# Renumbering the scratch rows of the expert results in a macaron block: partition, chunk, choice, tile

## The chip, the cores and the metric

The kernel runs on one core of a Trainium2 chip. The metric is the device time of one execution in microseconds (us). The profile is taken from one further execution of the same program.

## The reference, cut to what matters

Input and output are 2048 tokens of 128 float32 numbers. Three blocks follow one another, each added to the running sum `x`:

```
x = x + 0.5 * moe(layernorm(x))
x = x + mamba(layernorm(x))
x = x + 0.5 * moe(layernorm(x))

moe(h):    shared = gelu(h @ Wfc_s + bfc_s) @ Wproj_s + bproj_s
           p, e   = top 2 of softmax(h @ Wr), p divided by its sum
           routed = sum over the 2 choices k of
                    p[k] * (gelu(h @ Wfc[e[k]] + bfc[e[k]]) @ Wproj[e[k]] + bproj[e[k]])
           return shared + routed                   # 8 experts, 512 hidden units
mamba(h):  x, z = split(h @ W_in); depthwise convolutions of 4 taps and gelu on both
           delta = softplus(x @ W_xproj[:, :8] @ W_dt + b_dt), B and C from x @ W_xproj
           scan over the tokens, 16 states a channel; y = scan + D * x
           return concat(y, z) @ W_out
```

Each token has two expert results of 128 numbers per mixture block. They come out of the experts in the order of the experts, and are added to the token's row of `x`.

## The kernel before, in words

A tile is 128 tokens on the 128 partitions; there are 16 tiles, in four chunks of four tiles. `xres` holds the running sum as partition, tile, 128 columns. The mixture block runs twice (`ph` 0 and 1), with the mamba block between them.

In a mixture block VectorE picks the two experts of each token and counts out a slot for each (token, choice). GpSimd scatters the 4096 rows by an indirect DMA, 128 rows at a time, to the scratch `slots_dram` (`send`, L451), where each expert has a region of its own. A row carries 128 numbers, an ID and the gate. The ID is made once at the start by an iota (L431): partition * 32 + choice * 16 + tile. It says in which row of the second scratch, `back_dram` (4096 rows of 512 B), the expert's result for this token and choice is to be put.

The experts then take 39 tiles of 128 slots one after the other, in a ring of eight buffers. SyncE issues for each tile the load of its slots (L386) and of its expert's first weights (L375), once the store that used the buffer last has landed (L381). TensorE turns the slots, multiplies, and multiplies again (L1293, L1301, L1316), ScalarE applies the gelu (L626), VectorE copies, adds the bias and multiplies by the gate (L968, L977, L980). GpSimd stores each result tile with an indirect DMA (L475): 128 rows of 512 B, each to the row of `back_dram` that its ID names. Rows that only fill up a tile have an ID past the end and are not written.

When all stores have landed (waits of SyncE at L397; the second time also L399), SyncE issues four reloads, one a chunk (L402). Each brings 512 KB: per partition the four tiles of choice 0 and the four tiles of choice 1, which lie 8 KB apart in `back_dram`, as two runs of 2 KB. VectorE waits for a chunk (L841), adds choice 1 (L845) and choice 0 (L847) to `xres`. In the first block the layernorm of the mamba block follows chunk by chunk in the same loop (L1002 to L1007): L812, L818, L820, L829, L835 on VectorE, L449 on GpSimd, L563 on ScalarE, the transposes L1205 on TensorE. In the second block each chunk's output store follows (L409), and its landing ends the program.

The tile `back_sb`, into which the results are reloaded, holds per partition the choice, the tile and 128 columns. In the mamba block its memory is used again: the half of choice 0 as `u` and `y` (convolution, gelu, skip and output), the half of choice 1 as `delta`. Both are read and written in pieces of 128 x 512, a chunk each.

The order of the work is written out by hand, one program for each engine, with semaphores between them.

Of the kernel before, what the change touches and what calls it, by code (L numbers as in the profile page):

```python
# [13 lines left out]
I32 = mybir.dt.int32  # L14
U32 = mybir.dt.uint32
ALU = mybir.AluOpType
# [34 lines left out]
def macaron(nc, hidden, W_in, W_xproj, W_dt, b_dt, A_log, D_skip, W_out, K_x, b_x, K_z, b_z,  # L51
# [4 lines left out]
    with ExitStack() as ctx:  # L56
# [116 lines left out]
        sp_ln = view(NCH, CH)  # L173
        sp_one = view(NCH, CH)
        sp_err = view(NCH, CH)
        back = sb("back_sb", [P, TOPK, TILES, D])


        u = back[:, 0, :, :].rearrange("p t c -> p (t c)")
        y = u  # L180
        z = rows[:, 1, :, 0:D]
        dt_low = sb("dt_low", [RANK + 1, N])
        delta = back[:, 1, :, :].rearrange("p t c -> p (t c)")
        du_xp = sb("du_xp", [P, N + TAPS - 1])
        xp = du_xp
        du = du_xp[:, 0:N]
# [157 lines left out]
        def _(sp):  # L344
# [20 lines left out]
            def ffn(ph):  # L365
                first_slots = planned(mybir.EngineType.SP, 1, E * REGION - P)

                sp.wait_ge(pad_ok, ph + 1)
                for e in range(E):
                    at = sp.value_load(pad_at[0:1, e:e + 1], min_val=0, max_val=E * REGION - P)  # L370
                    sp.dma_start(slots_dram[bass.ds(at, P), :], pad_rows[:, :]).then_inc(padded, 16)
                def weights(i, r, first):
                    expert = nc.s_assert_within(first >> REGION_BITS, 0, E - 1,
                                                skip_runtime_bounds_check_because="slots number E regions of REGION")
                    sp.dma_start(slot_w[:, r, :], Wfc_b[bass.ds(expert, 1)].rearrange("o c f -> (o c) f")).then_inc(slot_in[r], 16)  # L375

                def load(i, r, k, value):
                    first = value(r)
                    if not known(k) or k:

                        sp.wait_ge(stored[r], 16 * (ph * uses(r) + k))  # L381
                    elif i == 0:

                        sp.wait_ge(sent, 16 * TOPK * TILES * (ph + 1))
                        sp.wait_ge(padded, 16 * E * (ph + 1))
                    sp.dma_start(slot_x[:, r, :], slots_dram[bass.ds(first, P), :]).then_inc(slot_in[r], 16)  # L386
                    if not known(k) or k:
                        weights(i, r, first)


                sp.wait_ge(plan_ok, ph + 1)
                for r, first in enumerate(first_slots(0, SLOTS)):
                    weights(r, r, first)
                in_order(sp, load, first_slots)

                for r in range(SLOTS):
                    sp.wait_ge(stored[r], 16 * uses(r) * (ph + 1))  # L397
                if ph:
                    sp.wait_ge(back_added, NCH)  # L399
                back_rows = back_dram.rearrange("(p k t) c -> p k (t c)", k=TOPK, p=P)  # L400
                for q in range(NCH):
                    sp.dma_start(back[:, :, q * TPC:(q + 1) * TPC, :].rearrange("p k t c -> p k (t c)"),  # L402
                                 back_rows[:, :, q * CH:(q + 1) * CH]).then_inc(back_in[q], 16)

            ffn(0)
            ffn(1)
# [7 lines left out]
        def _(pool):  # L414
# [13 lines left out]
            pool.iota(tile_no[:, :], pattern=[[1, MAX_TILES]], base=0, channel_multiplier=0, allow_small_or_imprecise_dtypes=True)  # L428
            pool.iota(tile_start[:, :], pattern=[[P, TILES]], base=0, channel_multiplier=0, allow_small_or_imprecise_dtypes=True)

            pool.iota(rows[:, :, :, ID].bitcast(I32), pattern=[[TILES, TOPK], [1, TILES]], base=0,  # L431
                      channel_multiplier=TOPK * TILES)
            pool.wait_ge(zeroed, 4)
            pool.affine_select(out=ident[:, :], in_=ident[:, :], compare_op=ALU.not_equal, fill=1.0, base=0,
                               pattern=[[-1, P]], channel_multiplier=1)
# [49 lines left out]
            def mamba():  # L485
# [6 lines left out]
                def add_ln(c):  # L492
                    cs = slice(c * CH, (c + 1) * CH)
                    pool.wait_ge(max_ok, c + 1)
                    pool.wait_ge(ln_ok, c + 1)
                    pool.tensor_tensor(delta[:, cs], delta[:, cs], sp_ln[:, c, :], ALU.add).then_inc(delta_pool, 1)

                def times_u(c):
                    cs = slice(c * CH, (c + 1) * CH)
                    pool.wait_ge(u_ok, c + 1)  # L500
                    pool.wait_ge(delta_pool, c)
                    pool.tensor_tensor(du[:, cs], delta[:, cs], u[:, cs], ALU.mult).then_inc(du_pool, 1)

                def late(c, n):
                    if c == 0 and n in (1, 5, 9):
# [45 lines left out]
        def _(act):  # L551
# [80 lines left out]
            def mamba():  # L632
                def gelu_u(c):
                    act.wait_ge(x_conv, c + 1)
                    nc.scalar.activation(u[:, c * CH:(c + 1) * CH], u[:, c * CH:(c + 1) * CH], ACT.Gelu,
                                         bias=vec[:, B_X:B_X + 1]).then_inc(u_ok, 1)

                def copy_xp(c):
# [89 lines left out]

                def copy_y(c):
                    act.wait_ge(summed, (c + 1) * STATES)  # L730
                    nc.scalar.activation(y[:, c * CH:(c + 1) * CH], bank[SUM_BANK[c % 2]][:, :], ACT.Copy).then_inc(y_ok, 1)

                def late(q, at):
                    if at == 12:
# [8 lines left out]
                def decays(c, n, s):  # L743
                    if c and n == 3:
                        copy_y(c - 1)
                    for q in range(EARLY):
                        late(q, s - STATES * (q + 1))
                    if s >= 2:
                        act.wait_ge(scanned, s - 1)
                    else:  # L750
                        act.wait_ge(max_ok, NCH)
                    if n == 0:
                        act.wait_ge(delta_pool if c else delta_ok, max(c, 1))
                    nc.scalar.activation(bank[DECAY_BANK[s % 2]][:, :], delta[:, c * CH:(c + 1) * CH], ACT.Exp,  # L754
                                         scale=a_neg[:, n:n + 1]).then_inc(decay_ok, 1)
                    act.wait_ge(c_ps, s + 1)
                    if s >= 4:
                        act.wait_ge(seen_ok, s - 3)
                    nc.scalar.activation(c_sb[:, s % 4, :], bank[C_BANK][:, :], ACT.Copy).then_inc(c_copied, 1)  # L759
# [32 lines left out]
        def _(dve):  # L792
# [46 lines left out]
            def add_back(ph, q):  # L839

                dve.wait_ge(back_in[q], 16 * (ph + 1))  # L841
                if q == 0:
                    dve.wait_ge(ys_added, NCH * (ph + 1))
                xq = xres[:, chunk(q), :]
                nc.vector.tensor_tensor(xq, xq, back[:, 1, chunk(q), :], ALU.add).then_inc(paired, 1)  # L845
                dve.wait_ge(paired, NCH * ph + q + 1)
                nc.vector.tensor_tensor(xq, xq, back[:, 0, chunk(q), :], ALU.add).then_inc(back_added, 1)  # L847
                dve.wait_ge(back_added, NCH * ph + q + 1)

            def add_mamba(q):  # L850
# [150 lines left out]
            def mamba():  # L1001
# [9 lines left out]
                def tap(c, k):  # L1011
                    cs = slice(c * CH, (c + 1) * CH)
                    taken = xp[:, c * CH + k:c * CH + k + CH]
                    if k == 0:
                        dve.wait_ge(xp_ok, min(c + 2, NCH))
                        ins = nc.vector.tensor_scalar(u[:, cs], taken, taps_x[:, 0:1], None, ALU.mult)
                    else:
                        dve.wait_ge(taps_done, tapped[c, k - 1])
                        ins = nc.vector.scalar_tensor_tensor(u[:, cs], taken, taps_x[:, k:k + 1], u[:, cs], ALU.mult, ALU.add)
                    if k == TAPS - 1:  # L1020
                        ins.then_inc(x_conv, 1)
                    else:
# [27 lines left out]

                def max_err(c):
                    dve.wait_ge(err_ok, c + 1)
                    nc.vector.scalar_tensor_tensor(delta[:, c * CH:(c + 1) * CH], bank[V_BANK[c]][:, :], 0.0, sp_err[:, c, :],
                                                   ALU.max, ALU.add).then_inc(max_ok, 1)

                def ln_sum(c):
                    cs = slice(c * CH, (c + 1) * CH)
                    dve.wait_ge(max_ok, c + 1)
                    dve.wait_ge(ln_ok, c + 1)
                    nc.vector.tensor_tensor(delta[:, cs], delta[:, cs], sp_ln[:, c, :], ALU.add).then_inc(delta_ok, 1)  # L1060

                def times_u(c):
                    cs = slice(c * CH, (c + 1) * CH)
                    dve.wait_ge(u_ok, c + 1)
                    dve.wait_ge(delta_ok, c + 1)
                    nc.vector.tensor_tensor(du[:, cs], delta[:, cs], u[:, cs], ALU.mult).then_inc(du_ok, 1)

                convolve_x(0)
                convolve_x(1)
# [123 lines left out]
        def _(pe):  # L1193
# [135 lines left out]
            def mamba():  # L1329
# [18 lines left out]
                def x4(c):  # L1348
                    pe.wait_ge(u_ok, c + 1)
                    if c >= 2:  # L1350
                        pe.wait_ge(low_ok, c - 1)
                        pe.wait_ge(rest_ok, c - 1)
                    nc.tensor.matmul(bank[4 + c % 2][0:96 + RANK, :], w_x4[:, :], u[:, c * CH:(c + 1) * CH],
                                     start=True, stop=True).then_inc(x4_ps, 1)

                def v(c):
# [49 lines left out]
                def skip(c):  # L1406
                    if c >= 2:
                        pe.wait_ge(xT_ok, NCH * 2 + c - 1)
                    nc.tensor.matmul(bank[SUM_BANK[c % 2]][:, :], skip_diag[:, :], u[:, c * CH:(c + 1) * CH],
                                     start=True, stop=False)  # L1410

                def add_state(s):
# [7 lines left out]
                def output(q):  # L1420
                    pe.wait_ge(y_ok, q + 1)
                    for t in range(q * TPC, (q + 1) * TPC):
                        o = bank[SUM_BANK[q % 2]][:, (t % TPC) * P:(t % TPC + 1) * P]
                        nc.tensor.matmul(o, z[:, t, :], w_out[:, 1, :], start=True, stop=False)
                        ins = nc.tensor.matmul(o, y[:, t * P:(t + 1) * P], w_out[:, 0, :], start=False, stop=True)
                    ins.then_inc(o_ps, 1)

                def late(q, at):
# [93 lines left out]
```

## Time and profile before

| | us |
|---|---|
| median of three runs | 468.43 (468.13 to 470.91) |
| the profiled execution | 468.8 |
| its span, from the first to the last instruction | 467.0 |
| busy in the span: TensorE matmul | 376.9 |
| busy: VectorE | 296.1 |
| busy: GpSimd | 253.3 |
| busy: ScalarE | 243.7 |

The profiled execution took 1.8 us more than its span, and 0.4 us more than the median. PE is TensorE's matmul, PEld its weight load, DVE VectorE, ACT ScalarE, POOL GpSimd, SP SyncE; a name with q (SPq) is the engine's instruction queue. The span falls into the routing and shared expert (to about 62 us), the first experts (to about 148 us), the mamba block (to about 335 us), and the second mixture block. L numbers are lines of the kernel before.

### The profile page before, as it was taken

The numbers are of one execution on the slowest core, as the hardware profiler recorded it, in microseconds if no ns is written. First come the engines' busy times: TensorE is split into PE (matmuls) and PEld (weight loads), VectorE is DVE, ScalarE is ACT, GpSimd is POOL, SyncE is SP. The second block draws the span as 40 slices with busy tenths as digits, with TensorE's granted clock in tenths as the row PEclk, the third lists the DMA queues.
The fourth block names the chain that finished last, engine by engine and source line by source line (L and its number), as shares of the span: only waits on it lengthen the run. The fifth ranks groups of instructions, "written<-read, shape, count | busy, mean of one in ns | idle before, by whom it ended". The sixth has DMA issues, their size and how long they took to land. (4 is left out here: it accounts for less than half of the span.)

```text
span 467.0 us, 8452 instructions
## 1 busy us (share of the span) xinstructions
PE 376.9 (81%) x2255; PEld 267.4 (57%) x2256; DVE 296.1 (63%) x836; ACT 243.7 (52%) x579; POOL 253.3 (54%) x256
## 2 busy tenths in 40 slices
PE   2889849999993199797978968977899799999940
PEld 2737649999992042232333423432467799899940
DVE  6769104444441868699999999999665144444424
ACT  3343216555552267976767646755644165565520
POOL 5578724455553300479866657887757044554540
PEclk9989959999998579979999997999999899999985
DMA  8613623676752300000000000000014536676708
GB/s 241 191 59 105 216 63 103 181 214 182 202 168 55 140 0 0 0 1 1 0 1 1 1 0 12 19 17 13 23 47 141 190 88 192 188 204 183 204 15 262
DMA packets 38914, 45.82 MB, mean 98 GB/s; under 512 B 6194, under 2 KB 23368, under 8 KB 38880
## 3 DMA queue, kind: packets, MB, share of 16 engines
q1 hardware_dynamic: 34192, 36.94, 28.2%
q0 software_dynamic: 4544, 8.47, 5.1%
q8 instruction: 15, 0.25, 0.2%
q14 instruction: 19, 0.16, 0.1%
q10 hardware_dynamic: 144, 0.00, 0.0%
HBM read 34.82 MB, written 11.49 MB: 99 GB/s over the span
## 5 line engine op out<-in xcount | busy, mean ns | idle before, releaser
L626 ACT ACTIVATE place<-bank,place 128x128 f32<-128x128 f32 x312 | 89.2, 369 | 90.6 <-PE bank L1301 90.6
L475 POOL DMA_INDIRECT back<-slot_y,slot_x x78 | 76.5, 981 | 98.1 <-DVE slot_y L980 83.9
L524 POOL TENSOR_TENSOR place<-place 128x512 f32<-128x512 f32 x64 | 81.1, 1279 | 31.2 <-DVE place L1134 30.1
L1301 PE MATMUL bank<-place 128*128 128x128 f32 x624 | 85.6, 283 | 0.0
L1316 PE MATMUL bank<-wproj,place 128*128 x624 | 84.0, 278 | 0.9 <-ACT place L626 0.9
L1134 DVE TENSOR_TENSOR_SCAN place<-bank,place 128x512 f32<-128x512 f32 x64 | 80.5, 1259 | 0.3 <-ACT bank L754 0.3
L1301 PEld LDWEIGHTS bank<-place 128*128 128x128 f32 x624 | 78.9, 199 | 0.4 <-DVE place L968 0.2
L457 POOL DMA_INDIRECT slots<-rows,slot x64 | 65.8, 1029 | 24.0 <-issue 16.5
L1417 PE MATMUL bank<-place,ident 128*128 128x512 f32 x128 | 70.7, 634 | 9.5 <-POOL place L524 9.3
L1316 PEld LDWEIGHTS bank<-wproj,place 128*128 128x128 f32 x624 | 75.8, 192 | 2.8 <-issue 2.2
L977 DVE TENSOR_TENSOR slot_y<-bank,b_out 128x128 f32<-128x128 f32 x78 | 22.8, 292 | 58.6 <-PE bank L1316 58.6
L754 ACT ACTIVATE bank<-back_sb,a_neg 128x512 f32<-128x512 f32 x64 | 44.0, 688 | 18.0 <-DVE place L1134 17.8
L759 ACT ACTIVATE place<-bank 128x512 f32<-128x512 f32 x64 | 38.0, 594 | 24.7 <-PE bank L1403 22.7
L968 DVE COPY place<-bank 128x128 f32<-128x128 f32 x78 | 22.8, 292 | 39.6 <-PE bank L1293 39.4
L1091 DVE TENSOR_TENSOR place<-du_xp,bank 128x512 f32<-128x512 f32 x64 | 42.6, 667 | 2.5 <-PE bank L1396 2.4
L1396 PE MATMUL bank<-parts,pick 96*128 96x512 bf16 x64 | 25.5, 401 | 15.6 <-DVE place L1091 12.7
L595 ACT ACTIVATE place<-bank,vec 128x512 f32<-128x512 f32 x32 | 22.0, 687 | 29.9 <-PE bank L1228 27.2
L1417 PEld LDWEIGHTS bank<-place,ident 128*128 128x128 f32 x128 | 22.3, 196 | 26.1 <-POOL place L524 20.3
L1228 PE MATMUL bank<-xT,wfc_s 128*128 128x512 f32 x64 | 34.4, 659 | 0.0
L1205 PE MATMUL bank<-ident,rows 128*128 128x128 f32 x48 | 10.8, 366 | 28.8 <-ACT rows L563 28.2
L1293 PE MATMUL bank<-ident,slot_x 128*128 128x128 f32 x78 | 22.1, 284 | 12.3 <-DMA slot_x<-slots 10.5
L1259 PEld LDWEIGHTS bank<-wproj,place 128*128 128x128 f32 x256 | 29.7, 192 | 2.8 <-issue 2.8
(147 smaller groups left out, 438.6 us busy)
## 6 DMA issues: line engine op xcount, KB each, us to landing
place<-in_L_ffn_Wfc_b_dram SPq DMA_DIRECT2D x78, 258.0 KB, 3.6
slot_x<-slots SPq DMA_DIRECT2D x78, 65.0 KB, 2.7
back_sb<-back SPq DMA_DIRECT2D x8, 512.0 KB, 6.4
back<-slot_y,slot_x POOLq DMA_INDIRECT x78, 3.4
slots<-pad_rows SPq DMA_DIRECT2D x16, 65.0 KB, 1.9
xres<-_attn_hidden_states_dram SPq DMA_DIRECT2D x4, 256.0 KB, 3.9
slots<-rows,slot POOLq DMA_INDIRECT x64
out_dram<-xres SPq DMA_DIRECT2D x4, 256.0 KB, 2.4
```

Source lines behind the costliest of these rows:

```text
L457: pool.indirect_dma_start(out=slots_dram[:, :], out_offset=bass.IndirectOffsetOnAxis(ap=slot[:, k, t:t + 1], axis=0), in_=rows[:, k, t, :] ...
L475: pool.indirect_dma_start(out=back_dram[:, :], out_offset=bass.IndirectOffsetOnAxis(ap=slot_x[:, r, ID:ID + 1].bitcast(I32), axis=0), in_= ...
L524: pool.tensor_tensor(seen[:, s % 4, :], state[:, n, :], c_sb[:, s % 4, :], ALU.mult).then_inc(seen_ok, 1)
L626: ins = nc.scalar.activation(slot_h[:, r % NEAR, h, :], bank[FC_BANK[r % NEAR]][:, h * P:(h + 1) * P], ACT.Gelu_apprx_tanh, bias=slot_w[:, ...
L754: nc.scalar.activation(bank[DECAY_BANK[s % 2]][:, :], delta[:, c * CH:(c + 1) * CH], ACT.Exp, scale=a_neg[:, n:n + 1]).then_inc(decay_ok, 1)
L759: nc.scalar.activation(c_sb[:, s % 4, :], bank[C_BANK][:, :], ACT.Copy).then_inc(c_copied, 1)
L1091: nc.vector.tensor_tensor(drive[:, s % 4, :], du[:, c * CH:(c + 1) * CH], bank[B_BANK[s % 2]][:, :], ALU.mult).then_inc(driven, 1)
L1134: nc.vector.tensor_tensor_scan(state[:, n, :], bank[DECAY_BANK[s % 2]][:, :], drive[:, s % 4, :], state[:, n, CH - 1:CH] if c else 0.0, AL ...
L1228: nc.tensor.matmul(bank[k % 2][:, :], wfc_s[:, k * P:(k + 1) * P], xT[:, LEFT + q * CH:LEFT + (q + 1) * CH], start=True, stop=True).then_i ...
L1301: ins = nc.tensor.matmul(bank[FC_BANK[r % NEAR]][:, h * P:(h + 1) * P], slot_w[:, r, h * P:(h + 1) * P], slot_xT[:, r % NEAR, :], start=Tr ...
L1316: ins = nc.tensor.matmul(bank[4 + r % NEAR][:, 0:D], slot_h[:, r % NEAR, h, :], wproj[:, bass.ds(expert * KH + h, 1), :].rearrange("p o c ...
L1417: nc.tensor.matmul(bank[SUM_BANK[c % 2]][:, :], ident[:, :], seen[:, s % 4, :], start=False, stop=(n == STATES - 1)).then_inc(summed, 1)
```

## The change: what it does

The ID of a result becomes partition * 32 + chunk * 8 + choice * 4 + tile within the chunk. So a chunk's eight rows of a partition (two choices, four tiles) are one run of 4 KB in `back_dram`, and the reload of a chunk is one run per partition instead of two. The tile `back_sb` takes the same order: partition, chunk, choice, 512 columns. The iota is made by two instructions instead of one. All readers and writers of `back_sb`, `u`, `y` and `delta` get the new place of their piece; a piece is as before 512 numbers in a row per partition.

```diff
-        back = sb("back_sb", [P, TOPK, TILES, D])
+        back = sb("back_sb", [P, NCH, TOPK, CH])
-        u = back[:, 0, :, :].rearrange("p t c -> p (t c)")
+        u = back[:, :, 0, :]
-        delta = back[:, 1, :, :].rearrange("p t c -> p (t c)")
+        delta = back[:, :, 1, :]
...
-                back_rows = back_dram.rearrange("(p k t) c -> p k (t c)", k=TOPK, p=P)
+                back_rows = back_dram.rearrange("(p q r) c -> p q (r c)", q=NCH, p=P)
                 for q in range(NCH):
-                    sp.dma_start(back[:, :, q * TPC:(q + 1) * TPC, :].rearrange("p k t c -> p k (t c)"),
-                                 back_rows[:, :, q * CH:(q + 1) * CH]).then_inc(back_in[q], 16)
+                    sp.dma_start(back[:, q, :, :].rearrange("p k c -> p (k c)"), back_rows[:, q, :]).then_inc(back_in[q], 16)
...
-            pool.iota(rows[:, :, :, ID].bitcast(I32), pattern=[[TILES, TOPK], [1, TILES]], base=0,
-                      channel_multiplier=TOPK * TILES)
+            for k in range(TOPK):
+                pool.iota(rows[:, k, :, ID].bitcast(I32).rearrange("p (q t) -> p q t", t=TPC), pattern=[[TOPK * TPC, NCH], [1, TPC]],
+                          base=k * TPC, channel_multiplier=TOPK * TILES)
...
-                nc.vector.tensor_tensor(xq, xq, back[:, 1, chunk(q), :], ALU.add).then_inc(paired, 1)
+                nc.vector.tensor_tensor(xq, xq, back[:, q, 1, :].rearrange("p (t c) -> p t c", c=D), ALU.add).then_inc(paired, 1)
...
-                nc.vector.tensor_tensor(xq, xq, back[:, 0, chunk(q), :], ALU.add).then_inc(back_added, 1)
+                nc.vector.tensor_tensor(xq, xq, back[:, q, 0, :].rearrange("p (t c) -> p t c", c=D), ALU.add).then_inc(back_added, 1)
...
-                    nc.scalar.activation(bank[DECAY_BANK[s % 2]][:, :], delta[:, c * CH:(c + 1) * CH], ACT.Exp,
+                    nc.scalar.activation(bank[DECAY_BANK[s % 2]][:, :], delta[:, c, :], ACT.Exp,
                                          scale=a_neg[:, n:n + 1]).then_inc(decay_ok, 1)
```

The other lines of the diff change `u[:, c * CH:(c + 1) * CH]` to `u[:, c, :]`, and `y` and `delta` likewise, in the convolution, the gelu, the softplus, the products and the output (L496, L502, L635, L731, L1016, L1019, L1053, L1060, L1066, L1353, L1409, L1425).

## Rows read from the trace of the kernel before

**Rows 1.** Waits of VectorE, 140 to 170 us, then 440 to 467: total, times, longest.
```profile
DVE xres L845 <- DMA back_sb<-back: 7.9, 1, 7.9
...
DVE xres L845 <- DMA back_sb<-back: 8.2, 2, 7.9
```

**Rows 2.** Chain of work that ended last, 440 to 467 us: start, duration, what.
```profile
451.12 2.11 DMA back<-slot_y,slot_x
...
453.44 0.59 SPq L402
...
454.07 5.79 DMA back_sb<-back
...
459.95 0.70 DVE xres L845
...
463.58 0.69 DVE xres L847
```

**Rows 3.** Instructions in order of time, 138 to 172 us: start, duration, [idle before].
```profile
147.99 2.58 SPq L402 DMA_DIRECT2D back_sb<-back  x4
152.89 0.69 DVE L845 TENSOR_TENSOR xres<-xres,back_sb 128x512 f32<-128x512 f32 x1 [7.92 <-DMA back_sb<-back]
...
155.74 0.68 DVE L845 TENSOR_TENSOR xres<-xres,back_sb 128x512 f32<-128x512 f32 x1
```

**Rows 4.** Lines L402, L354, L375: duration ns min/median/max; first reloads' landing; L375's landing.
```profile
L402 SPq DMA_DIRECT2D back_sb<-back x8: 586/612/625, 148.0 to 455.4; - x8
...
DMA to landing us min/median/max: 4.9/4.9/4.9
...
DMA to landing us min/median/max: 4.8/4.8/4.8
...
L354 SPq DMA_DIRECT2D b_out<-in_L_ffn_bproj_dram x1: 430/430/430, 12.4 to 12.4; - x1
...
L375 SPq DMA_DIRECT2D place<-in_L_ffn_Wfc_b_dram x78: 332/333/1148, 44.3 to 439.9; - x78
...
DMA to landing us min/median/max: 2.8/3.6/5.4
```

**Rows 5.** Windows: us; PE, PEld, DVE, ACT, POOL busy; PEclk, DMA share, GB/s.
```profile
149.20:149.70 0.50, 0.00 (x0) 0.00 (x0) 0.00 (x0) 0.00 (x0) 0.00 (x0) 0.50 0.43 61
...
151.20:151.70 0.50, 0.00 (x0) 0.00 (x0) 0.00 (x0) 0.00 (x0) 0.00 (x0) 0.50 0.86 193
...
459.00:460.00 1.00, 0.00 (x0) 0.00 (x0) 0.72 (x2) 0.00 (x0) 0.00 (x0) 0.50 1.03 397
...
3.00:4.00 1.00, 0.00 (x0) 0.00 (x0) 0.00 (x0) 0.00 (x0) 0.52 (x4) 1.00 1.09 328
```

**Rows 6.** DMA packets, MB, share of 16 engines: 149 to 152, 153 to 157, 15 to 16 us.
```profile
q1 hardware_dynamic: 259, 0.51, 71.7%
...
q1 hardware_dynamic: 673, 1.28, 88.5%
...
DMA packets 115, 0.33 MB, mean 333 GB/s; under 512 B 8, under 2 KB 35, under 8 KB 115
```

**Rows 7.** Line L475, 60 to 150 us, then 380 to 452: landing of the stores.
```profile
DMA to landing us min/median/max: 2.1/3.4/4.5
...
DMA to landing us min/median/max: 2.1/3.4/4.7
```

**Rows 8.** Lines L845, L847, L754: duration ns min/median/max, first and last start.
```profile
L845 DVE TENSOR_TENSOR xres<-xres,back_sb x8: 681/692/693, 152.9 to 462.9; 128x512 f32<-128x512 f32 x8
L847 DVE TENSOR_TENSOR xres<-xres,back_sb x8: 691/691/693, 153.6 to 463.6; 128x512 f32<-128x512 f32 x8
...
L754 ACT ACTIVATE bank<-back_sb,a_neg x64: 671/687/696, 199.4 to 324.1; 128x512 f32<-128x512 f32 x64
```

**Rows 9.** Instructions in order of time, 0 to 28 us, GpSimd.
```profile
2.14 0.18 POOL L431 IOTA rows<- 128x32 int32 x1
...
5.71 1.04 POOL L449 TENSOR_TENSOR rstd<-std,minus_half 128x4 f32<-128x4 f32 x1 [1.84 <-DVE std L820]
```

More of the change, by code:

```diff
@@ L495, in add_ln @@
                     pool.wait_ge(ln_ok, c + 1)
-                    pool.tensor_tensor(delta[:, cs], delta[:, cs], sp_ln[:, c, :], ALU.add).then_inc(delta_pool, 1)
+                    pool.tensor_tensor(delta[:, c, :], delta[:, c, :], sp_ln[:, c, :], ALU.add).then_inc(delta_pool, 1)
                 def times_u(c):
@@ L501, in times_u @@
                     pool.wait_ge(delta_pool, c)
-                    pool.tensor_tensor(du[:, cs], delta[:, cs], u[:, cs], ALU.mult).then_inc(du_pool, 1)
+                    pool.tensor_tensor(du[:, cs], delta[:, c, :], u[:, c, :], ALU.mult).then_inc(du_pool, 1)
                 def late(c, n):
@@ L634, in gelu_u @@
                     act.wait_ge(x_conv, c + 1)
-                    nc.scalar.activation(u[:, c * CH:(c + 1) * CH], u[:, c * CH:(c + 1) * CH], ACT.Gelu,
+                    nc.scalar.activation(u[:, c, :], u[:, c, :], ACT.Gelu,
                                          bias=vec[:, B_X:B_X + 1]).then_inc(u_ok, 1)
@@ L730, in copy_y @@
                     act.wait_ge(summed, (c + 1) * STATES)
-                    nc.scalar.activation(y[:, c * CH:(c + 1) * CH], bank[SUM_BANK[c % 2]][:, :], ACT.Copy).then_inc(y_ok, 1)
+                    nc.scalar.activation(y[:, c, :], bank[SUM_BANK[c % 2]][:, :], ACT.Copy).then_inc(y_ok, 1)
                 def late(q, at):
@@ L1015, in tap @@
                         dve.wait_ge(xp_ok, min(c + 2, NCH))
-                        ins = nc.vector.tensor_scalar(u[:, cs], taken, taps_x[:, 0:1], None, ALU.mult)
+                        ins = nc.vector.tensor_scalar(u[:, c, :], taken, taps_x[:, 0:1], None, ALU.mult)
                     else:
                         dve.wait_ge(taps_done, tapped[c, k - 1])
-                        ins = nc.vector.scalar_tensor_tensor(u[:, cs], taken, taps_x[:, k:k + 1], u[:, cs], ALU.mult, ALU.add)
+                        ins = nc.vector.scalar_tensor_tensor(u[:, c, :], taken, taps_x[:, k:k + 1], u[:, c, :], ALU.mult, ALU.add)
                     if k == TAPS - 1:
@@ L1052, in max_err @@
                     dve.wait_ge(err_ok, c + 1)
-                    nc.vector.scalar_tensor_tensor(delta[:, c * CH:(c + 1) * CH], bank[V_BANK[c]][:, :], 0.0, sp_err[:, c, :],
+                    nc.vector.scalar_tensor_tensor(delta[:, c, :], bank[V_BANK[c]][:, :], 0.0, sp_err[:, c, :],
                                                    ALU.max, ALU.add).then_inc(max_ok, 1)
@@ L1059, in ln_sum @@
                     dve.wait_ge(ln_ok, c + 1)
-                    nc.vector.tensor_tensor(delta[:, cs], delta[:, cs], sp_ln[:, c, :], ALU.add).then_inc(delta_ok, 1)
+                    nc.vector.tensor_tensor(delta[:, c, :], delta[:, c, :], sp_ln[:, c, :], ALU.add).then_inc(delta_ok, 1)
                 def times_u(c):
@@ L1065, in times_u @@
                     dve.wait_ge(delta_ok, c + 1)
-                    nc.vector.tensor_tensor(du[:, cs], delta[:, cs], u[:, cs], ALU.mult).then_inc(du_ok, 1)
+                    nc.vector.tensor_tensor(du[:, cs], delta[:, c, :], u[:, c, :], ALU.mult).then_inc(du_ok, 1)
                 convolve_x(0)
@@ L1352, in x4 @@
                         pe.wait_ge(rest_ok, c - 1)
-                    nc.tensor.matmul(bank[4 + c % 2][0:96 + RANK, :], w_x4[:, :], u[:, c * CH:(c + 1) * CH],
+                    nc.tensor.matmul(bank[4 + c % 2][0:96 + RANK, :], w_x4[:, :], u[:, c, :],
                                      start=True, stop=True).then_inc(x4_ps, 1)
@@ L1408, in skip @@
                         pe.wait_ge(xT_ok, NCH * 2 + c - 1)
-                    nc.tensor.matmul(bank[SUM_BANK[c % 2]][:, :], skip_diag[:, :], u[:, c * CH:(c + 1) * CH],
+                    nc.tensor.matmul(bank[SUM_BANK[c % 2]][:, :], skip_diag[:, :], u[:, c, :],
                                      start=True, stop=False)
@@ L1424, in output @@
                         nc.tensor.matmul(o, z[:, t, :], w_out[:, 1, :], start=True, stop=False)
-                        ins = nc.tensor.matmul(o, y[:, t * P:(t + 1) * P], w_out[:, 0, :], start=False, stop=True)
+                        ins = nc.tensor.matmul(o, y[:, t // TPC, (t % TPC) * P:(t % TPC + 1) * P], w_out[:, 0, :], start=False, stop=True)
                     ins.then_inc(o_ps, 1)
```

## The prediction

> **What bounds the kernel now.** No engine bounds the whole span, so the question is where the span waits for the operation that changes, the reload of the expert results. I read four views for that. First the waits of VectorE, around the end of each mixture block [rows 1]: in the first block it waits 7.9 us for a reload, in the second 8.2 us in two waits, 16.1 us in all, and each of these ends with the landing of `back_sb`. Second the chain that ended last [rows 2]: the last store of a result tile lands (2.11 us), SyncE issues the first reload at 453.44 us and the second at 454.07, the second lands 5.79 us after its issue, then six adds of 0.70 us run without a gap and the output store ends the program. Third the order of time after the first block [rows 3]: TensorE, ScalarE and GpSimd have no work there, VectorE starts at 152.89 us when the first chunk lands, and from then the layernorm, the transposes and the whole mamba block hang on it. So the reload lies openly on the path twice, and a gain in its first chunk is a gain in the span. Fourth, what such a wait is made of [rows 4]: a reload's issue holds SyncE's queue for 0.612 us (median of eight), and the first chunk lands 4.9 and 4.8 us after its issue began. The rest of the 7.9 us is the last store's landing and SyncE's own steps, and these the change leaves alone. All that it could ever touch is 2 x 4.85 = 9.7 us, 2.1% of the time.
>
> **The change, part by part.**
>
> *Issue.* One run per partition makes a plainer pattern. Loads of one run per partition took 0.430 us to issue (L354, 4 KB per partition) and 0.332 us (L375), against 0.612 us of the reload [rows 4]. I take 0.430, the row with the same shape: the first chunk's data starts 0.18 us earlier in each block, the second's 0.36. Bounds: 0 (the length comes of something else) to 0.612 - 0.332 = 0.28 us. Nothing queued behind is hurt; SyncE has only the next reloads there.
>
> *Transfer.* The reload's rate is low when it begins and high when it ends: 61 GB/s at 149.2 us, 193 GB/s two us later with the DMA engines 0.86 busy, and 397 GB/s in the second block's late stretch [rows 5]. The packets say it in time per packet [rows 6]. From 149 to 152 us, 259 packets of 2 KB took 0.717 x 16 engines x 3 us / 259 = 133 ns each; from 153 to 157, 0.885 x 16 x 4 / 673 = 84 ns. So an early packet costs 49 ns more than a late one. Chunk 0 is 256 packets, 16 on each of 16 engines: 16 x 49 ns = 0.78 us. If that extra is paid once per packet, half the packets save half of it, 0.39 us in each block. If it is paid per byte, they save nothing; if the longer runs remove it, 0.78 us. I take 0.39, the middle, since the same 2 KB packet has both prices and so the extra is a delay around the packet rather than its bytes. That a packet can be longer than 2 KB at all, another row of the same group shows: at 15 to 16 us 80 packets of at least 2 KB carry at least 0.33 - 35 x 0.002 = 0.26 MB, 3.2 KB each.
>
> The Trainium skill ("DMA: Bandwidth & Descriptors", Specifications) says that a transfer reaches line rate from 512 B on, which speaks against this term: 2 KB runs would have nothing to gain. The trace agrees for a load that reads whole tiles in a row: its 512 B packets ran at 328 GB/s from 3 to 4 us [rows 5]; it does not for the first 3 us of the reload. By this rule the transfer term is 0, and the sum is that of the second case below.
>
> *The second chunk in the second block.* VectorE waits for it 0.3 us, 8.2 less 7.9 [rows 1]. The first landed at 453.44 + 4.8 = 458.24, the second at 459.86, 1.62 us later; with 0.18 us less issue between them it is 1.44, which is what two adds take (0.70 + 0.02 + 0.70 and a gap). I take 0.25 us off, bounds 0 to 0.3. In the first block there is no such term: between two chunks' adds lie 155.74 - 152.89 = 2.85 us of VectorE work [rows 3], more than the 1.6 us or so of a chunk.
>
> *What is late next.* In the first block VectorE works without a gap after its first add, so the shift runs on through it. In the second, the chain is chunk 0, eight adds, one store; later chunks have landed before their turn, and the store is the same.
>
> *The stores.* Each result row of 512 B goes to another place in the scratch; a partition's rows still lie 16 KB apart. Three landings of stores lie on the chain of the second block, and I count as many in the first. The two blocks route differently and so write different places, yet their landings are 2.1/3.4/4.5 and 2.1/3.4/4.7 us [rows 7]: the place hardly matters. I take 0, with 0.2 us for each of six landings as bound both ways, 1.2 us.
>
> *The engines.* Every operand of `back_sb` stays 512 numbers in a row. L845 reads the half of choice 1 and L847 that of choice 0, 8 KB apart, at 692 and 691 ns; the 64 decays that read all four places of `delta` lie between 671 and 696 ns [rows 8]. I take 0; moving these pieces by some KB has no price in these rows. The additional iota costs at most another 0.18 us on GpSimd at 2.14 us; GpSimd then idles 1.84 us before L449 [rows 9], which covers it. Without that cover it would cost those 0.18 us.
>
> **The sum.** 2 x (0.18 + 0.39) + 0.25 = 1.39 us faster. The profiled execution took 468.8 us (span 467.0 and 1.8 around it), so it would take 467.4; it stood 0.4 above the median, and from the median of 468.43 the time is 467.0 us.
>
> **The rivals.** *Only the issue gets shorter.* The packets' early price goes by bytes, or the 4 KB runs are cut in two again, so that in this part the change doesn't do what it says. For it: the reload ends at 397 GB/s with 2 KB packets, so these are no bar by themselves. Against it: 133 against 84 ns. Gain 2 x 0.18 + 0.25 = 0.6 us: 467.8 us.
>
> *The slow start goes away.* The quickest 258 KB load, one run per partition, landed in 2.8 us [rows 4]; the other 254 KB at 397 GB/s are 0.65 us more, so a chunk could land in 3.45 us instead of 4.85. Gain 2 x 1.4 + 0.3 = 3.1 us: 465.3 us. Against it: those loads read one closed stretch, the reload reads 128 stretches 16 KB apart.
>
> *Slower: a chunk comes from too narrow a part of the scratch.* Chunk 0 then reads one window of 4 KB in every 16 KB, where it read two of 2 KB, 8 KB apart. If memory banks follow the address bits that are now fixed, fewer of them serve a chunk. For it: the rate rises as the other chunks, with other windows, come into flight [rows 5]. Against it: the share of the addresses is a quarter in both kernels. At half the rate, the 512 KB at some 200 GB/s (2.6 us) take 2.6 us longer; less 0.18 us of issue this is 2.4 us a block, in the second block the same for the whole chain: 473.3 us. It decides as soon as chunk 0 lands later than 4.85 us after its issue. The Trainium skill ("DMA: Bandwidth & Descriptors", Latency and other measured facts) tells of copies whose rows lie large powers of two apart and that lose half their rate; the pitch there is 512 KiB or more, here 16 KB in both kernels, and no run here shows such a loss.
>
> **How the numbers follow.** Chances: the forecast 0.52, only the issue 0.28, slow start gone 0.08, narrow window 0.12 (from a slight loss to its full price). What a measurement of this kernel can tell from no change is about 1%, 4.7 us. The upper bounds give 2 x (0.28 + 0.78) + 0.3 = 2.4 us and with the stores 3.6, down to 464.8, which is also near the case of the vanished start; both together are rare, so I set the low end at 465.2. The high end takes the second case with the stores against it, 467.8 + 1.2 = 469.0, and the light half of the narrow window: 469.6. Faster by over 1% needs the vanished start and the stores together, 0.03; slower by over 1% needs the full narrow window or more, 0.05; within 1%, 0.92.
>
> **What would show it.** Issue: L402's duration near 0.43 us. Packets: half as many in the reload, of 4 KB. Transfer: the first chunks landing about 4.3 us after issue, and VectorE's first wait near 7.4 us in both blocks; at 4.7 the second case holds, at 3.5 the third, over 4.9 the narrow window. Second chunk: one wait instead of two at the end. Stores: median 3.4 us as before. What would make it wrong is a landing of stores that moves, since they lie on the path six times, or any group outside the reload whose mean changes.

## The result and the profile after

The changed kernel took 465.53 us (median of 10, 462.94 to 467.24) against 468.28 us before (10 runs). The ratio is 0.9927, 95% interval 0.9902 to 0.9953, that is 3.4 us less (the medians lie 2.75 us apart, the means 3.4). Three later comparisons of the same two kernels, on three different chips, gave 0.9985 (0.9956 to 1.0014), 0.9984 (0.9959 to 1.0009) and 0.9945 (0.9910 to 0.9980). The mean of the four is 0.996, 1.9 us.

The waits of VectorE for the reload, around the first and the second block, against [rows 1]:

```profile
DVE xres L845 <- DMA back_sb<-back: 6.9, 1, 6.9
...
DVE xres L845 <- DMA back_sb<-back: 7.1, 1, 7.1
```

16.1 us of waiting became 14.1 (14.0 by the rounded rows), and the second wait of the second block, 0.28 us, is gone. The chain that ended last, against [rows 2]:

```profile
447.83 2.12 DMA back<-slot_y,slot_x
...
450.16 4.01 DMA back_sb<-back
...
454.20 0.70 DVE xres L845
...
459.28 0.69 DVE xres L847
```

It now goes through the first chunk's landing instead of the second's, and then through eight adds without a gap. The reload's line, with the landing of the first reload of each block, against [rows 4]; then its packets in the 3 us that begin 1 us after the first issue, against the first of [rows 6]; then the landings of the stores in the two blocks, against [rows 7]:

```profile
L402 SPq DMA_DIRECT2D back_sb<-back x8: 331/430/433, 146.8 to 451.5; - x8
...
DMA to landing us min/median/max: 3.9/3.9/3.9
...
DMA to landing us min/median/max: 4.0/4.0/4.0
...
q1 hardware_dynamic: 227, 0.86, 88.9%
...
DMA to landing us min/median/max: 2.1/3.3/4.2
...
DMA to landing us min/median/max: 2.1/3.1/3.8
```

Issue and landing fell. The packets are 4 KB: 0.889 x 16 x 3 / 227 = 188 ns each, 94 ns for 2 KB where it was 133.

The profiled span fell by 4.3 us, more than the reload explains. In order of time, each piece from one row of the timeline to the next (first transpose of the experts, last store, first add), before and after:

| stretch | before | after | difference |
|---|---|---|---|
| start to the experts | 64.87 | 65.16 | +0.3 |
| experts, first block | 80.86 | 79.35 | -1.5 |
| last store to first add | 7.16 | 6.17 | -1.0 |
| to the experts of the second block | 216.20 | 215.93 | -0.3 |
| experts, second block | 82.03 | 81.22 | -0.8 |
| last store to first add | 7.13 | 6.37 | -0.8 |
| wait for the second chunk | 0.28 | 0 | -0.3 |

So the reload gives 2.0 us, and the two stretches of the experts, in which only the places of the stores differ, 2.3 us.

### The profile page after: what moved, and what is told of

It reads as the page before. It is cut to its first block and busy times, and to the rows that moved or that the text cites. A ratio compares the mean times of both kernels' runs of the same rounds, so it can differ in the third digit from the quotient of the medians.

```text
span 462.7 us, 8453 instructions
## 1 busy us (share of the span) xinstructions
PE 375.4 (81%) x2255; PEld 267.4 (58%) x2256; DVE 295.8 (64%) x836; ACT 243.2 (53%) x579; POOL 253.3 (55%) x257
## 5 line engine op out<-in xcount | busy, mean ns | idle before, releaser
L475 POOL DMA_INDIRECT back<-slot_y,slot_x x78 | 76.5, 980 | 95.8 <-DVE slot_y L980 77.0
L524 POOL TENSOR_TENSOR place<-place 128x512 f32<-128x512 f32 x64 | 80.9, 1273 | 31.1 <-DVE place L1134 30.1
L1134 DVE TENSOR_TENSOR_SCAN place<-bank,place 128x512 f32<-128x512 f32 x64 | 80.4, 1257 | 0.3 <-ACT bank L754 0.3
L754 ACT ACTIVATE bank<-back_sb,a_neg 128x512 f32<-128x512 f32 x64 | 44.0, 688 | 18.1 <-DVE place L1134 17.8
```

The costliest lines, as they stand in the source:

```text
L475: pool.indirect_dma_start(out=back_dram[:, :], out_offset=bass.IndirectOffsetOnAxis(ap=slot_x[:, r, ID:ID + 1].bitcast(I32), axis=0), in_= ...
L524: pool.tensor_tensor(seen[:, s % 4, :], state[:, n, :], c_sb[:, s % 4, :], ALU.mult).then_inc(seen_ok, 1)
L1134: nc.vector.tensor_tensor_scan(state[:, n, :], bank[DECAY_BANK[s % 2]][:, :], drive[:, s % 4, :], state[:, n, CH - 1:CH] if c else 0.0, AL ...
```

## Experiments: is it the length of the run?

The forecast's reason (A) was that fewer packets save a delay that each pays. The rival (B) was that bytes that lie close together are read faster, whatever the packet. The first edit takes the new places of the rows (with the iota of the changed kernel), but leaves the tile in its old order, so that a partition's 4 KB arrive as two packets:

```diff
-                back_rows = back_dram.rearrange("(p k t) c -> p k (t c)", k=TOPK, p=P)
+                back_rows = back_dram.rearrange("(p q k t) c -> p q k (t c)", q=NCH, k=TOPK, p=P)
...
-                                 back_rows[:, :, q * CH:(q + 1) * CH]).then_inc(back_in[q], 16)
+                                 back_rows[:, q, :, :]).then_inc(back_in[q], 16)
```

> The rows lie in the scratch as in the changed kernel (a chunk's eight rows of a partition together), but the tile keeps the old order, so each partition's 4 KB arrive as two packets of 2 KB. Theory A (the extra time of an early packet is paid per packet, so it is their number that counts; the places of rows do nothing, to the stores neither): first chunk lands 4.8 to 4.9 us after its issue as before, issue near 0.6 us, stores' median 3.4 us, time as before, 468.3 within 0.2%. Theory B (neighbouring bytes are read faster and rows that lie closer are stored faster, the packet's length does nothing): first landing about 4.2 us (3.6 of transfer as in the changed kernel and 0.6 of issue), stores' median 3.1 to 3.3, time near 466.

Its reload line, all landings, and the packets of the same 3 us as above:

```profile
L402 SPq DMA_DIRECT2D back_sb<-back x8: 382/468/470, 147.9 to 453.5; - x8
DMA to landing us min/median/max: 4.0/5.4/6.6
...
q1 hardware_dynamic: 401, 0.79, 86.4%
```

The packets are 2 KB, and cost 0.864 x 16 x 3 / 401 = 103 ns instead of 133; the first chunks land 4.0 and 4.1 us after issue. A has fallen: the early price was not the packet's. Ratio 0.9964 (0.9935 to 0.9992). Of B's numbers the transfer held (3.6 us after the issue). The issue, too, was short, and the stores' medians were 3.4 and 3.5 us, as A had them: the closer places do not show in the stores.

The mirror image keeps the old places (and the old iota) and takes the new tile. Against the changed kernel:

```diff
-                back_rows = back_dram.rearrange("(p q r) c -> p q (r c)", q=NCH, p=P)
+                back_rows = back_dram.rearrange("(p k t) c -> p k (t c)", k=TOPK, p=P)
...
-                    sp.dma_start(back[:, q, :, :].rearrange("p k c -> p (k c)"), back_rows[:, q, :]).then_inc(back_in[q], 16)
+                    sp.dma_start(back[:, q, :, :], back_rows[:, :, q * CH:(q + 1) * CH]).then_inc(back_in[q], 16)
```

> The rows lie in the scratch as before (two runs of 2 KB, 8 KB apart), the tile has the new order. Both theories: packets of 2 KB, first landing 4.8 to 4.9 us, stores' median 3.4, time as before within 0.2%. If it is as fast as the changed kernel, the order of the tile in the engines' memory is the cause and both theories fall.

```profile
L402 SPq DMA_DIRECT2D back_sb<-back x8: 585/612/624, 148.4 to 455.3; - x8
...
DMA to landing us min/median/max: 4.7/4.7/4.7
...
DMA to landing us min/median/max: 4.8/4.8/4.8
```

As expected, issue and first landings are those of before; ratio 1.0002 (0.9974 to 1.0030). The tile's order is not the cause.

## Experiments: what is bad about the old places?

Four edits of the numbering, each profiled once. Four runs of 1 KB, 4 KB apart:

> A chunk's 4 KB of a partition lie in four runs of 1 KB, 4 KB apart; the tile is that of the changed kernel. Theory B1 (what counts is whether a partition's bytes are one run in the scratch): worse than before, first landing over 5.0 us from its issue. Theory B2 (what counts is how far the bytes lie apart; four runs over 12 KB are spread wider than two over 8 KB): also over 5.0 us. Theory P (the 128 streams that start 16 KB apart slow one another, and the second run adds another such set): about 5 us or more. If the landing stays at 4.8 or falls, all three are wrong and only the merged 4 KB is special.

Two runs of 2 KB, 4 KB apart (choice base 8, chunk pair 16):

> Two runs of 2 KB per partition, 4 KB apart instead of 8 KB; everything else as in the changed kernel. B1: as before, first landing 4.7 to 4.9 us, issue 0.61 us. B2: between, 4.3 to 4.6 us. P: 4.7 to 4.9 us.

The kernel before with a block of 36 rows a partition instead of 32 (the size of the scratch, its view and the bound of the stores follow):

```diff
+PITCH = 36
...
-                      channel_multiplier=TOPK * TILES)
+                      channel_multiplier=PITCH)
```

> The kernel before, its two runs 8 KB apart, but a partition's block in the scratch is 18 KB long instead of 16 KB (four rows of each are never used), so that neighbouring partitions are not a power of two apart. P: the slow start goes, first landing 4.2 us or less with an issue of 0.6 us. B1 and B2: 4.7 to 4.9 us as before. Stores: if their landing hangs on a 16 KB pitch, the median falls below 3.3 us.

And the scratch in the order of tiles:

> The scratch in the order chunk, choice, tile, partition: a chunk is one closed stretch of 512 KB, but each partition's share of it comes in eight runs of 512 B, 64 KB apart. B1: by far the worst, first landing over 5.5 us. B2: the same, over 5.5 us. If it is the stretch as a whole that must be closed (over all partitions) and not a partition's share: 4.2 us or less. Stores: a tile's rows then lie within some 128 KB instead of 2 MB; if their closeness counts, the stores' median falls below 3.1 us, else 3.3 to 3.5 us.

The reload lines with all landings, in the order 4 KB apart, blocks of 18 KB, 1 KB runs, tile order:

```profile
L402 SPq DMA_DIRECT2D back_sb<-back x8: 382/467/472, 147.5 to 455.3; - x8
DMA to landing us min/median/max: 3.8/5.1/6.4
```
```profile
L403 SPq DMA_DIRECT2D back_sb<-back x8: 382/466/471, 145.4 to 452.3; - x8
DMA to landing us min/median/max: 3.9/5.2/6.4
```
```profile
L402 SPq DMA_DIRECT2D back_sb<-back x8: 585/628/632, 149.1 to 455.5; - x8
DMA to landing us min/median/max: 4.3/7.2/8.3
```
```profile
L402 SPq DMA_DIRECT2D back_sb<-back x8: 383/994/1447, 147.0 to 454.3; - x8
DMA to landing us min/median/max: 3.9/5.5/6.0
```

Nearly every expectation missed. Only two landings came as a theory wanted: P's at 18 KB, though with a short issue, and that of the closed stretch in the order of tiles. Runs 4 KB apart are as quick as one run (3.9 and 3.8 us); so are runs 8 KB apart, once a block is 18 KB long (3.9 and 4.0); runs of 512 B land the first chunk in 4.0 and 3.9 us. Runs of 1 KB land the first chunk in 4.5 and 4.3 us, and the later ones late. So neither the run's length nor a partition's closeness sorts these kernels, and B falls in both its forms. P falls with the runs 4 KB apart, whose partitions start 16 KB apart as before. For the stores, the tile order gave medians of 3.3 and 2.9 us, too mixed to say that places matter to them.

One thing sorts these kernels: the issue takes 0.59 to 0.63 us where the reload is slow (before, the mirror image, 1 KB runs) and 0.33 to 0.47 where it is quick with at most two runs a partition. The listing of the compiled program shows what differs. In the kernel before, the distance of two partitions (4096 numbers) is just twice that of two runs (2048), and the compiler has folded both into one walk of 256 (each pair is a step, counted in float32 numbers, and how often it is taken):

```
before    out=back_sb [[4096,128],[2048,2],[1,512]]  in=back [[2048,256],[1,1],[1,512]]
changed   out=back_sb [[4096,128],[1,1024]]          in=back [[4096,128],[1,1024]]
18 KB     out=back_sb [[4096,128],[2048,2],[1,512]]  in=back [[4608,128],[2048,2],[1,512]]
```

The 1 KB runs are folded to a walk of 512. But with the fold goes another trait: all the runs of such a chunk start evenly a power of two apart. Two theories, then: M, the folded walk, which no longer agrees with the tile's 128 x 2; U, the even places. Two more edits part them. One DMA per choice leaves every row in its old place, but has nothing to fold:

```diff
-                    sp.dma_start(back[:, :, q * TPC:(q + 1) * TPC, :].rearrange("p k t c -> p k (t c)"),
-                                 back_rows[:, :, q * CH:(q + 1) * CH]).then_inc(back_in[q], 16)
+                    for k in range(TOPK):
+                        sp.dma_start(back[:, k, q * TPC:(q + 1) * TPC, :].rearrange("p t c -> p (t c)"),
+                                     back_rows[:, k, q * CH:(q + 1) * CH]).then_inc(back_in[q], 16)
...
-                dve.wait_ge(back_in[q], 16 * (ph + 1))
+                dve.wait_ge(back_in[q], 16 * TOPK * (ph + 1))
```

> The kernel before with every row in its old place, but each chunk's reload issued as two DMAs, one per choice, each of one run of 2 KB per partition. Theory M (in the kernel before the compiled reload walks the scratch as 256 runs evenly 8 KB apart, on the other side the tile as 128 x 2 runs; this uneven pair makes the issue long and the start slow, and neither places nor lengths matter): each issue 0.33 to 0.43 us, both halves of chunk 0 landed by 4.3 us after the first issue, rate of 350 GB/s within 2 us of the first data. Theory U (starts that lie evenly a power of two apart are read slowly): same bytes at the same places, so landing at 4.8 us or more.

And 18 rows for the 16 of a choice keep the fold (256 runs 9 KB apart) without a power of two; the two unused rows are 1 KB after each choice, not 2 KB as the expectation has it:

> The kernel before with 2 KB of unused rows after each choice's 16 rows: the 256 runs of a chunk lie evenly 9 KB apart, so that the compiled reload again walks them as 256 x 512 against 128 x 2 x 512, but no distance is a power of two. M: as before, issue 0.61 us, first landing 4.6 to 4.9 us. U: first landing 4.2 us or less.

Two rates of the reload, 1 and 3 us after the first issue began, at 9 KB and then with blocks of 18 KB (us, busy times, clock, DMA share, GB/s):

```profile
148.13:148.63 0.50, 0.00 (x0) 0.00 (x0) 0.00 (x0) 0.00 (x0) 0.00 (x0) 0.50 0.09 16
...
150.13:150.63 0.50, 0.00 (x0) 0.00 (x0) 0.00 (x0) 0.00 (x0) 0.00 (x0) 0.50 1.08 393
```
```profile
146.45:146.95 0.50, 0.00 (x0) 0.00 (x0) 0.00 (x0) 0.00 (x0) 0.00 (x0) 0.50 0.73 102
...
148.45:148.95 0.50, 0.00 (x0) 0.00 (x0) 0.00 (x0) 0.00 (x0) 0.00 (x0) 0.50 1.05 406
```

At 9 KB the issue is 0.586 to 0.625 us, and the first bytes move 1.3 to 1.4 us after it began, where at 18 KB they move after 1.0; then the rate is soon high. The first chunks land at 4.3 us in both blocks. Before, the rate was 193 GB/s at about the second of these points [rows 5]. Both theories are half right: with the pitch moved from 8 to 9 KB, the fold kept, 4.85 becomes 4.3, and without the fold, at 18 KB, 3.9 to 4.0. With one DMA per choice the issue (0.33 to 0.43 us) and the first chunk (both halves there after 4.03 us) came as M had it, and U's 4.8 us did not; but M's rate of 350 GB/s did not come either, 332 was followed by 197. This run shows U by itself once it has a partner that differs in the places alone, the same DMAs with blocks of 18 KB:

> One DMA per choice as in the earlier run, each 128 x 512 on both sides, with the partition's block 18 KB long: the same DMAs, only the places differ. U: the rate reaches 380 GB/s within 2.5 us of the first data (it stayed under 330 for 3.5 us with 16 KB), and the second block's waits for chunks 1 and 2 (0.58 and 1.08 us there) go. Against U: the rate and the waits stay.

First issue of the reload and first add in the first block; old places, then 18 KB:

```profile
L403 SPq DMA_DIRECT2D back_sb<-back x16: 331/432/432, 147.5 to 455.5; - x16
...
151.49 0.69 DVE L846 TENSOR_TENSOR xres<-xres,back_sb 128x512 f32<-128x512 f32 x1 [7.07 <-DMA back_sb<-back]
```
```profile
L404 SPq DMA_DIRECT2D back_sb<-back x16: 331/432/432, 147.9 to 457.3; - x16
...
151.26 0.69 DVE L847 TENSOR_TENSOR xres<-xres,back_sb 128x512 f32<-128x512 f32 x1 [6.34 <-DMA back_sb<-back]
```

From 147.46 to 151.49 it is 4.03 us, from 147.95 to 151.26 3.31, and in the second block 4.05 and 3.37: the places alone are worth 0.7 us. U's other numbers missed: the waits for later chunks in the second block (0.58 and 1.08 us) shrank to one of 1.25 and did not go, and the rate touched 389 GB/s and fell back. What the additional DMAs cost there is open.

That places count is shown, then; that the power of two is what is bad about them is not. In the changed kernel and with runs 4 KB apart the partitions start evenly 16 KB apart, a power of two as well, and their first chunks land in 3.8 to 4.1 us. Another trait sorts all these kernels: how much of each 8 KB of the scratch the runs of one chunk cover. It is a quarter where the reload is slow (before, the mirror image, 1 KB runs, old places with one DMA per choice), half in the changed kernel and with runs 4 KB apart, and all of it at 9 KB, at 18 KB and in the order of tiles. This was worked out from the numberings after the runs, and no run tests it by itself.

Timed, the 18 KB blocks, that is the kernel before without either cause and with its 2 KB runs:

> The kernel before with blocks of 18 KB, timed: numbering, tile and 2 KB runs as before, but neither the 256-run walk nor the even power of two. M and U together: as fast as the changed kernel, ratio within 0.2% of it, so that the longer run is worth nothing by itself.

Ratio 0.9970 (0.9938 to 1.0001), the changed kernel beside it 0.9945 (0.9910 to 0.9980). First landings were 3.7 and 3.8 us, and VectorE waited 6.8 and 6.9 us, no longer than in the changed kernel. The difference of 0.25% is a little over what was expected, and each ratio lies in the other's interval. The longer run is worth nothing that shows here.

## Experiments: the surplus of the first comparison, and a faster version

> The changed kernel unchanged, on the same chip as the others. First landing 3.9 to 4.0 us, time 0.5 to 0.9% under the kernel before. Theory A with chance in the stores: the stretch from the experts' first matmul to the last store differs from 79.4 us (first block) and its stores' median from 3.1 to 3.3 by as much as before and after differ. Theory B: that stretch is again about 79.4 us against 80.9 before, stores' median 3.1 to 3.3.

> The kernel before, looked at a second time, to see how far its own expert stretches move. Theory B and any steady effect of the stores' places: 80.9 us from the first matmul of the first block's experts to its last store again, within 0.3, stores' median 3.4. If chance makes the difference: another length, by 1 us or more.

> The changed kernel a third time, beside the try and the kernel before. By the reload alone (waits of VectorE 0.8 to 1.1 us shorter in each block) the ratio is 0.995 to 0.997; the two measured so far were 0.9927 and 0.9985.

> The changed kernel, timed a fourth time. If the reload is all that the change moves (waits of VectorE 2 us shorter in total), the ratio to the kernel before is 0.995 to 0.998; if the surplus of the first measurement (0.9927) is steady, 0.992 to 0.994.

The ratios stand at the top: the second and third lie above what was expected of them, and the fourth lies between its two ranges. The stretch from the experts' first transpose to the last store (us), in six profiled executions:

| kernel | first block | second block |
|---|---|---|
| before | 80.9 | 82.0 |
| before, again | 81.1 | 80.4 |
| changed | 79.4 | 81.2 |
| changed, 2nd | 80.9 | 81.0 |
| changed, 3rd | 81.2 | 82.9 |
| changed, 4th | 80.3 | 81.3 |

Mean before 81.0 and 81.2, changed 80.4 and 81.6. The stretches move by up to 2 us between executions of one kernel, and not with the change. Nor do the stores' landings: medians of 3.2 to 3.6 us in the three repeats of the changed kernel, 3.3 to 3.6 in the two executions of the kernel before. The reload, on the other hand, is nearly the same in each: VectorE waits 14.1 to 14.2 us in the four executions of the changed kernel, 16.1 and 15.7 before. The 15.7 is without a wait for the second chunk, whose add came only 0.07 us late:

```profile
456.59 0.69 DVE L845 TENSOR_TENSOR xres<-xres,back_sb 128x512 f32<-128x512 f32 x1 [7.84 <-DMA back_sb<-back]
457.32 0.69 DVE L847 TENSOR_TENSOR xres<-xres,back_sb 128x512 f32<-128x512 f32 x1
458.11 0.69 DVE L845 TENSOR_TENSOR xres<-xres,back_sb 128x512 f32<-128x512 f32 x1
```

So 1.5 to 2 us is the steady gain, and the rest of the first comparison's 3.4 us came back in none of the profiles. Why one comparison gives 0.9927 and another 0.9985, whose intervals just fail to meet, is open.

Two tries at a faster version reload and add chunk 0 in halves (the adds and the iota, not shown, follow):

```diff
-                for q in range(NCH):
+                for h in range(2):
+                    sp.dma_start(back[:, 0, h, :], back_rows[:, 0, h * CH:(h + 1) * CH]).then_inc(half_in[h], 16)
+                for q in range(1, NCH):
```

> A try at a faster version: the changed kernel with chunk 0 reloaded and added in two halves of two tiles (256 KB each, one run of 2 KB per partition, with their own semaphores); chunks 1 to 3 as changed. The first half lands 3.3 to 3.6 us after its issue instead of 3.95, VectorE's first wait is some 0.5 us shorter in each block, and the second half comes before its turn; the shorter adds cost VectorE 0.1 us more. So 0.6 to 0.9 us under the changed kernel, 0.15 to 0.2%, if the reload's start is still on the path. If the landing hardly falls, it is a fixed delay and not the chunk's size that makes up the 3.95 us, and the time is that of the changed kernel.

> Chunk 0 in halves as in the try before, but a partition's block in the scratch is 18 KB long. Theory U (runs of 2 KB that start evenly 16 or 8 KB apart are read slowly): the rate rises to 380 GB/s within 2.5 us of the first data, the first half lands at 3.0 us after issue as in the try, chunk 1 comes without the 1.8 us of waiting that the try had; VectorE's waits are 6.2 us in each block against 7.1 in the changed kernel, and the time is 1 to 1.6 us under the changed kernel. If the halves themselves slow the rest (more DMAs), chunk 1 is again waited for by 1 us or more and nothing is won.

Waits of VectorE in the second block, first half and later chunks, 16 KB and then 18 KB:

```profile
DVE xres L852 <- DMA back_sb<-back: 6.2, 1, 6.2
DVE xres L864 <- DMA back_sb<-back: 2.3, 2, 1.8
```
```profile
DVE xres L853 <- DMA back_sb<-back: 5.9, 1, 5.9
DVE xres L865 <- DMA back_sb<-back: 3.1, 2, 2.6
```

The first half comes early, as hoped, and the next chunk is late by as much or more. Ratios to the kernel before 0.9995 (0.9964 to 1.0025) and 1.0021 (0.9997 to 1.0045): no gain is left. Blocks of 18 KB did not cure it, so here it is not U.

## Why the prediction was right or wrong

- **The bound.** Right. The reload lay openly on the path twice, and each tenth saved in the first chunk's landing shows in VectorE's wait.
- **Issue.** Right way, too small: 0.18 us forecast, 0.606 - 0.331 = 0.27 measured for the first issues. The nearest row was taken as 0.430; the first of four reloads took 0.331, the lower bound's row. The reason named, a plainer pattern, is right as far as it goes; what was not plain was the folded walk. Two runs without the fold took 0.385 us (18 KB), so the fold is 0.22 of the 0.27 and the single run 0.05.
- **Transfer.** This is the step that failed, in size and in reason. Landing less issue fell from 4.28 to 3.57 us and from 4.21 to 3.67, 0.6 on average against 0.39. The prediction read 133 against 84 ns as a delay paid per packet, since one packet length had both prices. Packets of 2 KB at other places cost 103 ns and land as early as those of 4 KB, so the length is worth nothing here. What fell was the price of the old places, and of a late start behind the folded walk. That the term had the right sign was luck: the new numbering, made for longer runs, also moved the rows and undid the fold. The Trainium skill's line rate from 512 B on ("DMA: Bandwidth & Descriptors", Specifications), which the prediction set aside on that reading, agrees with these runs: 2 KB runs at other places, unfolded, landed in 3.7 to 4.1 us and 4 KB runs in 3.9 to 4.1.
- **The second chunk.** 0.25 forecast, and the wait of 0.28 is gone. But it was no steady wait: in the second execution of the kernel before it was 0.07 us, so the term rested on one profile.
- **Stores, engines, iota.** Zero was right within what the profiles can tell. L754 took 686 ns, L845 and L847 both 692 (687, 692 and 691 before), the two iotas 0.26 us where GpSimd then idled 1.74.
- **The sum.** 2 x (0.27 + 0.6) + 0.28 = 2.0 us is what the terms measured, against 1.39; most of the gap is the transfer term. The first comparison's 3.4 us is more than twice the forecast; about 1.4 of it lies outside the reload, and three repeats (0.7, 0.8 and 2.6 us) did not hold it; what made it is open. The median, 465.5 us, lay in the range.
- **The narrow window, the slower rival.** It had the right kind of cause with the wrong sign: places do matter, and the old ones were the bad ones. The prediction counted a quarter of the addresses in both kernels, which holds for each 16 KB; of each 8 KB it is a quarter before and half after. It also said that no run showed a loss by pitch. The kernel before did show one, in the very rows that were read as a slow start [rows 5]: its runs were 8 KB apart, and 1 KB of padding after each choice took off 0.5 us (with one DMA per choice, 16 KB apart, 2 KB took off 0.7). The Trainium skill ("DMA: Bandwidth & Descriptors", Latency and other measured facts) tells of copies at pitches of 512 KiB and more and of a cure by 4 KiB of padding. The cure agrees in kind; but the changed kernel, also 16 KB apart, shows no such loss.

## What to carry to other kernels

Compare the issue times of DMAs of the same size first: 0.61 against 0.33 to 0.47 us told of a folded walk before any experiment. If a strided reload starts slowly, pad its pitch off the power of two as a first trial, ahead of reordering data. And where a kernel's runs differ by 1%, take the gain from the waits in several profiles, not from one ratio.

## What the runs showed of the hardware

Not expected: from 2.5 to 4.5 us after its issue began, a reload whose runs of 2 KB start evenly 8 KB apart ran at 160 to 283 GB/s, and at 332 to 397 with 9 KB from start to start. A walk of 256 runs against a tile of 128 x 2 took 0.2 us longer to issue, and its data came 0.3 to 0.4 us later. Smaller DMAs in greater number brought their first 256 KB after 2.7 to 3.1 us, and the following chunks later than in the changed kernel.
